# An adaptive-LayerNorm attention and FFN block on eight cores: rows of x contiguous by group, and a new sequence of loads and calls

**Trace summary.** The page is one execution under the profiler, slowest core; times in us unless marked ns, Lnnn a source line. Parts: engine busy times, 40 slices in busy tenths (PEclk is TensorE's granted clock), DMA queues, the critical chain, the costliest instruction groups (busy, mean ns, idle before and its releaser), DMA issues.

```text
span 105.5 us, 2109 instructions; the slowest of 8 cores (101.6 to 105.5 us)
## 1 busy us (share of the span) xinstructions
PE 85.4 (81%) x780; PEld 71.1 (67%) x780; DVE 76.7 (73%) x182; ACT 60.0 (57%) x106; POOL 67.0 (64%) x74
## 2 busy tenths in 40 slices
PE   0019996789999999499999999733599999999970
PEld 0019994487499988287888788622476988878850
DVE  0404859999988999796398568799999997522741
ACT  4030995399959899670453255791274555596200
POOL 7140503999879589609588994989372230999930
PEclk9999999999999999975999999999557999999997
DMA  3899999899981000000000000000000000000022
GB/s 81 198 278 179 193 365 411 256 318 336 364 289 56 3 0 6 0 0 0 0 0 3 6 0 6 0 0 0 0 0 9 0 0 0 0 0 6 0 98 101
DMA packets 5246, 9.40 MB, mean 89 GB/s; under 512 B 370, under 2 KB 2802, under 8 KB 5236
## 3 DMA queue, kind: packets, MB, share of 16 engines
q1 hardware_dynamic: 5236, 9.27, 29.1%
HBM read 8.74 MB, written 0.52 MB: 88 GB/s over the span
## 4 chain that ended last, share of the span: by engine, by line
PE 39%; DVE 31%; DMA 10%; POOL 7%; issue 5%; ACT 3%; SPq 3%; DVEq 0%; ACTq 0%
DMA x_sb<-in_x 10%; PE bank L1218 8%; PE bank L1351 5%; PE bank L1352 5%; DVE stats L705 3%; PE bank L1370 3%; PE bank L1372 3%; DVE neg L743 2%; DVE rot L734 2%; POOL n_lo L367 2%; DVE neg L736 2%; DVE k_pre L756 2%; PE bank L1143 2%; DVE n_hi L719 2%; PE bank L1173 2%
## 5 line engine op out<-in xcount | busy, mean ns | idle before, releaser
L1173 PE MATMUL bank<-wa_hi,n_hi 128*128 128x256 f16 x56 | 15.3, 273 | 0.8 <-POOL n_lo L367 0.5
L1177 PE MATMUL bank<-wa_hi,n_lo 128*128 128x256 f16 x56 | 15.3, 272 | 0.0
L1175 PE MATMUL bank<-wa_lo,n_hi 128*128 128x256 f16 x56 | 15.3, 272 | 0.0
L361 POOL TENSOR_TENSOR rot<-rot,neg 128x512 f32<-128x512 f32 x10 | 13.7, 1383 | 2.0 <-DVE neg L736 2.0
L1351 PE MATMUL bank<-n_hi,w 128*128 128x256 f16 x64 | 14.4, 276 | 0.3 <-issue 0.2
L1352 PE MATMUL bank<-n_lo,w 128*128 128x256 f16 x64 | 14.4, 275 | 0.0
L351 POOL TENSOR_TENSOR rstd<-var_s,minus_half 128x4 f32<-128x4 f32 (+1 forms) x5 | 6.6, 1322 | 11.7 <-DVE var_s L714 11.6
L1218 PE MATMUL bank<-k_pre,n 128*128 128x256 f32 x48 | 12.7, 420 | 0.0
L413 POOL TENSOR_TENSOR hid_lo<-n 128x512 f16<-128x512 f32 x7 | 8.3, 1217 | 6.2 <-ACT n L615 6.2
L584 ACT ACTIVATE n<-x_sb,offset,rstd 128x256 f32<-128x256 f32 x16 | 8.5, 591 | 5.9 <-POOL offset L355 5.9
L367 POOL TENSOR_TENSOR n_lo<-o,n_hi 128x512 f16<-128x512 f32 x7 | 8.2, 1191 | 5.2 <-DVE n_hi L719 5.2
(11 more groups left out here) (144 smaller groups left out, 226.1 us busy)
## 6 DMA issues: line engine op xcount, KB each, us to landing
x_sb<-in_x SPq DMA_DIRECT2D x8, 256.0 KB, 9.0
wmod<-in_w_mod_b SPq DMA_DIRECT2D x1, 1024.0 KB, 9.8
wf<-in_w_up SPq DMA_DIRECT2D x1, 1024.0 KB, 12.8
wf<-in_w_gate SPq DMA_DIRECT2D x1, 1024.0 KB, 15.0
wf<-in_w_down SPq DMA_DIRECT2D x1, 1024.0 KB, 16.5
wa<-in_w_vqg SPq DMA_DIRECT2D x1, 768.0 KB, 11.7
wmod<-in_w_mod_a SPq DMA_DIRECT2D x1, 512.0 KB, 5.8
wa<-in_w_k SPq DMA_DIRECT2D x1, 256.0 KB, 7.8
```

The source lines that it names most:

```text
L361: nc.gpsimd.tensor_tensor(pairs(rot[:, u % 2]), pairs(rot[:, u % 2]), pairs(neg[:, u % 2])[:, :, ::-1], ALU.add)\
L1173: nc.tensor.matmul(dst[:, s], n1_hi[:, g, c, toks], wa_hi[:, c, cols], start=s == 0 and c == 0, stop=False, skip_group_check=True)
L1175: nc.tensor.matmul(dst[:, s], n1_hi[:, g, c, toks], wa_lo[:, c, cols], start=False, stop=False, skip_group_check=True)
L1177: nc.tensor.matmul(dst[:, s], n1_lo[:, g, c, toks], wa_hi[:, c, cols], start=False, stop=False, skip_group_check=True)
```

**Starting point.**

| what | value |
|---|---|
| time, median of 3 runs | 107.76 us (106.89 to 107.88) |
| profiled execution: its own time | 107.24 us |
| profiled execution: span of the slowest core | 105.5 us (cores 101.6 to 105.5) |
| busy: TensorE, VectorE, GpSimd, ScalarE | 85.4, 76.7, 67.0, 60.0 us |
| mean granted TensorE clock of the profiled core | 0.946 |
| chain that ended last: TensorE, VectorE, DMA, GpSimd | 39%, 31%, 10%, 7% of the span |

**Computes.**

```python
mod = (silu(c) @ wmod).reshape(2, 6, 1, 256)
sa, ca, ga, sb, cb, gb = (mod[:, n] for n in range(6))
ga, gb = (sign(g) * maximum(abs(g), 0.25) for g in (ga, gb))      # sign(0) = 1
h = layernorm(x) * (1 + ca) + sa
q, k = elu(rope(h @ Wq.T + bq)) + 1, elu(rope(h @ Wk.T + bk)) + 1     # per head
v, g = h @ Wv.T + bv, sigmoid(h @ Wg.T + bg)
# S, Z: sums of k v^T and of k over all chunks up to and with the token's own
x = x + ga * ((g * (q S) / (q Z + 1e-6)) @ Wo.T + bo)
h = layernorm(x) * (1 + cb) + sb
# wu, wg, wd = ternary(W) = clip(round(W / mean|W|), -1, 1) * mean|W|
x = x + gb * ((silu(h @ wu.T) * (h @ wg.T)) @ wd.T)
```

**Change tried.** The rows of x lie in DRAM as one block of 256 KB for each group, 2 KB for each partition; before, a partition's rows of all groups lay side by side, so that a group's load read 2 KB out of every 16 KB. The list of loads and the lists of calls on GpSimd, ScalarE, VectorE and TensorE have a new sequence. No operation is added or removed. The diff, with stretches left out:

```diff
@@ -292,29 +292,29 @@
                 sp.dma_start(ba[::BIAS_ROWS // 2], b_attn.broadcast_to([2, 4 * D])).then_inc(s_ba, 16)
             def load_x(g):
-                sp.dma_start(x_sb[:, tiles(g)], x[:, tiles(g)]).then_inc(x_loaded[g], 16)
+                sp.dma_start(x_sb[:, tiles(g)], x[g].rearrange("p (s d) -> p s d", s=TILES)).then_inc(x_loaded[g], 16)
             chunked = lambda w: w.rearrange("(c p) n -> p c n", p=P)
-            load_x(ORDER[0])
-            sp.dma_start(small[:], small_t).then_inc(s_small, 16)
-            sp.dma_start(wmod[:, :, 0:2 * D], chunked(w_mod_a)).then_inc(s_wmod_a, 16)
-            load_x(ORDER[1])
             load_x(ORDER[2])
             load_biases()
+            sp.dma_start(small[:], small_t).then_inc(s_small, 16)
+            load_x(ORDER[0])
+            load_x(ORDER[1])
+            sp.dma_start(wmod[:, :, 0:2 * D], chunked(w_mod_a)).then_inc(s_wmod_a, 16)
             sp.dma_start(wa32[:, :, K], chunked(w_k)).then_inc(s_wk, 16)
             load_x(ORDER[3])
             load_x(ORDER[4])
             sp.dma_start(wa32[:, :, D:4 * D], chunked(w_vqg)).then_inc(s_wvqg, 16)
-            sp.dma_start(rope[:], rope_t).then_inc(s_rope, 16)
             load_x(ORDER[5])
             load_x(ORDER[6])
+            sp.dma_start(rope[:], rope_t).then_inc(s_rope, 16)
             sp.dma_start(wmod[:, :, 2 * D:6 * D], chunked(w_mod_b)).then_inc(s_wmod_b, 16)
+            sp.dma_start(wf32[:, 0].rearrange("p (c e) -> p c e", c=DC), chunked(w_up)).then_inc(s_wf[0], 16)
+            load_x(ORDER[7])
+            sp.dma_start(wf32[:, 1].rearrange("p (c e) -> p c e", c=DC), chunked(w_gate)).then_inc(s_wf[1], 16)
+            sp.dma_start(mask[:], mask_t).then_inc(s_mask, 16)
             sp.dma_start(wo32[:], chunked(w_out)).then_inc(s_wo, 16)
             sp.dma_start(bo_rows[:], b_out.broadcast_to([P, D])).then_inc(s_wo, 16)
-            sp.dma_start(wf32[:, 0].rearrange("p (c e) -> p c e", c=DC), chunked(w_up)).then_inc(s_wf[0], 16)
-            sp.dma_start(mask[:], mask_t).then_inc(s_mask, 16)
-            load_x(ORDER[7])
-            sp.dma_start(wf32[:, 1].rearrange("p (c e) -> p c e", c=DC), chunked(w_gate)).then_inc(s_wf[1], 16)
             sp.dma_start(wf32[:, 2].rearrange("p (e d) -> p e d", e=EC), w_down.rearrange("(e p) d -> p e d", p=P)).then_inc(s_wf[2], 16)
@@ -423,34 +423,34 @@
             norm_factors(1)
             norm_factors(2)
             norm_low(1)
+            norm_factors(3)
             norm_low(2)
             add_rope(0)
-            norm_factors(3)
             norm_low(3)
+            add_rope(1)
+            add_rope(2)
             norm_low(4)
-            add_rope(1)
-            output_weights()
-            add_rope(2)
+            norm_low(5)
             add_rope(3)
-            norm_low(5)
-            norm_low(6)
             norm_factors(4)
             add_rope(4)
...
@@ -620,79 +620,79 @@
...
+            bias_high()
             condition()
             normalise(0)
-            bias_high()
             key_weights_high()
-            modulate_first(0)
             normalise(1)
             normalise(2)
+            modulate_first(0)
             modulate_first(1)
+            normalise(3)
+            weights_high()
             modulate_first(2)
-            normalise(3)
             normalise(4)
-            weights_high()
+            normalise(5)
             modulate_first(3)
+            value_bias()
+            modulate_first(4)
             exp(0)
-            modulate_first(4)
...
+            exp(9)
+            down_gates()
             values(1)
-            exp(9)
+            output_high()
             attention_high(0, 0)
+            queries(1)
             attention_high(0, 1)
             ternary(1)
+            ternary(2)
             gate_tanh(1)
-            queries(1)
-            load_silu()
-            ternary(2)
             attention_high(1, 0)
             attention_high(1, 1)
...
             modulate(0)
             ternary(3)
             silu(0, 0)
...
-            silu(0, 3)
-            silu(1, 0)
             hidden_high(0, 1)
             hidden_high(0, 2)
+            silu(1, 0)
             silu(1, 1)
+            load_silu()
             hidden_high(0, 3)
             hidden_high(1, 0)
...
@@ -971,79 +971,79 @@
...
-            condition()
+            bias_low()
             tile_stats(0)
             mean_var(0)
             tile_stats(1)
             tile_stats(2)
+            condition()
             mean_var(1)
+            key_weights_low()
+            spread_condition()
+            tile_stats(3)
+            tile_stats(4)
             modulation()
+            mean_var(2)
             spread_shift()
-            key_weights_low()
-            tile_stats(3)
             norm_high(0)
-            spread_condition()
-            tile_stats(4)
-            mean_var(2)
-            bias_low()
             norm_high(1)
-            norm_high(2)
-            rotate(0)
             tile_stats(5)
             tile_stats(6)
             mean_var(3)
             weights_low(0)
+            weights_low(1)
+            norm_high(2)
+            rotate(0)
+            norm_high(3)
             cut_above(0)
-            weights_low(1)
+            rotate(1)
             elu_one(0)
-            norm_high(3)
+            rotate(2)
+            cut_above(1)
...
             mean_var(4)
-            elu_one(2)
             cut_above(3)
-            norm_high(5)
-            norm_high(6)
-            rotate(4)
+            value_weights()
             elu_one(3)
-            value_weights()
+            second_columns()
             rotate(5)
             cut_above(4)
             add_abs()
-            second_columns()
+            gate_signs()
+            elu_one(4)
             scales()
-            elu_one(4)
             clip(1)
+            norm_high(6)
             norm_high(7)
...
@@ -1058,24 +1058,24 @@
...
             silu_gate(1, 0)
             silu_gate(1, 1)
+            compare(4)
             silu_gate(1, 2)
             silu_gate(1, 3)
+            split_last()
             gate_first()
-            split_last()
             finish(0)
             finish(1)
...
@@ -1375,35 +1375,35 @@
...
+            keep_busy(6)
             mod_columns(0)
             turn_rows(0)
-            keep_busy(6)
             turn_rows(1)
+            sum_value_bias()
             turn_rows(2)
             project_unit(0, "k")
-            sum_value_bias()
+            turn_rows(3)
             project_unit(1, "k")
-            turn_rows(3)
             turn_rows(4)
             project_unit(2, "k")
+            turn_rows(5)
+            mod_columns(1)
+            sum_prefix(0)
+            project_unit(6, "k")
+            project_unit(6, "q")
             gate_row()
-            turn_rows(5)
+            project_unit(3, "k")
+            sum_prefix(1)
+            turn_rows(6)
+            project_unit(4, "k")
             project_values(0)
-            project_unit(6, "k")
-            turn_rows(6)
-            sum_prefix(0)
-            mod_columns(1)
-            project_unit(6, "q")
-            project_unit(3, "k")
-            project_gate(0)
-            project_unit(4, "k")
-            sum_prefix(1)
             mean_magnitudes()
             turn_rows(7)
+            turn_queries(0)
             sum_kv(0)
             sum_prefix(2)
-            turn_queries(0)
             project_unit(5, "k")
+            project_gate(0)
             project_unit(7, "k")
             project_unit(7, "q")
             sum_prefix(3)
@@ -1411,28 +1411,28 @@
             sum_prefix(5)
             numerator_states(0)
             prefix_state()
+            numerator(0)
             project_values(1)
-            numerator(0)
-            sum_kv(1)
-            project_gate(1)
             turn_output(0, 0)
             turn_output(0, 1)
+            sum_kv(1)
+            turn_queries(1)
             project_output(0, 0)
-            turn_queries(1)
             project_output(0, 1)
+            project_gate(1)
             numerator_states(1)
             numerator(1)
             turn_output(1, 0)
+            turn_norm(0, 0)
             turn_output(1, 1)
-            turn_norm(0, 0)
             turn_norm(0, 1)
             project_output(1, 0)
             project_output(1, 1)
             up_gate(0, 0)
             up_gate(0, 1)
+            up_gate(0, 2)
...
@@ -1441,8 +1441,8 @@
             down(0, 0)
             down(0, 1)
             down(0, 2)
+            down(1, 0)
             down(0, 3)
-            down(1, 0)
             down(1, 1)
             down(1, 2)
             down(1, 3)
@@ -1477,7 +1477,7 @@
         valid[:, :first // P] = 1.0
         own = slice(first // P, (first + OWN) // P)
         arrays = {
-            "x": rows.reshape(SLOTS, P, D).transpose(1, 0, 2),
+            "x": rows.reshape(GROUPS, TILES, P, D).transpose(0, 2, 1, 3).reshape(GROUPS, P, TILES * D),
```

(115 more changed lines are left out.)

**Estimate beforehand.** The prediction took order as the limit: fixed lists waiting for one another, on top of TensorE work busy for most of the span. +1.0 - 1.2 - 0.9 - 0.5 = -1.6 us gave 106.2 us, range 103.3 to 108.9.

**Outcome.** New time over old: 1.0111, so slower.

| | median | range |
|---|---|---|
| before | 107.16 us | 106.33 to 109.08 (20 runs) |
| after | 108.06 us | 107.55 to 108.59 (20 runs) |
| ratio | 1.0111 | 95% interval 1.0091 to 1.0131 |

What follows compares the result with a forecast made beforehand.

Steps and rivals of the forecast that it cites:

- Front: Start of the kernel: first projection some 3 us later, partly offset by bias work split ahead of it; net 1.0 us lost.
- Second modulation columns: Middle: VectorE makes these columns earlier in its list, against TensorE's 1.5 us wait for them; 1.2 us gained.
- Gate projection in the gap: Before the second own group is turned: its gate projection moves into TensorE's 2.9 us wait; 0.9 us gained.
- 0.5 us of clock: Behind the gap at 70 to 75 us: a shorter gap may save part of the half-clock stretch; 0.5 us gained.
- Layout of x: Loads of x: the new layout was taken as worth 0.
- The other side: TensorE idle 4 us before the first projection, then half clock costs 2.5 us: 108.9 us; chance of over 1% slower 0.28.

**Why the prediction was wrong.**

**Main cause.** The new sequence of the last quarter, from the second LayerNorm on (the tail), costs about 1.4 us: with that tail alone put back, the changed kernel fell from 108.06 us (1.011 of the kernel before) to 106.59 us (0.998 of it). In it, one VectorE call is enough to make a loss of that size: with `compare(4)`, a ternary cut of the down weights, moved late in the kernel before and nothing else changed, the time rose from 107.3 to 108.6 us (interval of the ratio 1.002 to 1.029), and TensorE waited 1.5 us for it ahead of the down projection (1.0 us in the changed kernel, on every core).

In the changed kernel putting this call back alone gave nothing (108.01 us), since ScalarE's new order there releases in one row the splits by which GpSimd takes the low float16 part off the hidden values, and beside them the compare takes 3.7 us instead of 2.04, in its old place as in the new. With the first splits moved away from it as well, the compare had its 2.03 us again, but then the normalisation of the second LayerNorm met a split (1.69 us instead of 0.73). Only with VectorE's whole tail in its old order did the stretch from the first up product to the first down product fall from 16.1 to 15.25 us, on three cores; before it was 14.8 to 15.1.

**The step that failed: the sum stopped before the tail.** The forecast added the front (+1.0), two waits in the middle (-1.2 and -0.9) and the clock (-0.5), and gave the moves behind the first up product no term and no reason for that. On the slowest core the new kernel was in fact 0.6 us ahead at the first up product (79.2 against 79.8 us), and then took 16.0 to 16.5 us to the first down product in place of 14.8 to 15.1. With 1.4 us for the tail in the sum, and nothing for the gap and the clock (the second step that failed, below), it comes to +1.2 us, and the sign turns.

**Front: 1.0 us lost.** The first projection was forecast 3 us later and came 3.4 us later; the modulation columns, which it waits for, began 3.0 us later. The delay was right, the price was not. With loads and first calls put back in the changed kernel the time was 108.11 us, the same: the price is 0 there. Some 2 of the 3 us turned into waits: with the front back TensorE idled 2.8 to 3.4 us from the first projection to the end of the prefix sums, in place of 1.1. Where the rest went was not isolated.

**Second modulation columns, 1.2 us gained.** TensorE's wait of 1.5 us for these columns is gone, and so is that of 1.3 us for the bias; a new one of 1.0 us for a key group came in the prefix sums. From the first projection to the end of the prefix sums the cores took 39.2 to 40.6 us in place of 42.2 to 45.3. Part of that is clock: before, the four late cores showed a mean granted clock of 0.66 over 5 us behind one of these waits; after, all cores showed 1.00 from 25 to 70 us. This paid for the late front. But with the old tail put back, the new layout, front and middle together came to 106.59 us (0.994 to 1.003 of the kernel before), and the new layout alone to 106.48 us (0.976 to 0.998): no gain of the new front and middle beyond that of the layout is shown.

**Gate projection in the gap, 0.9 us gained, and 0.5 us of clock.** The gate projection was to fill TensorE's wait for the attention output. The products did move: TensorE was busy 2.13 us of 70 to 75 us instead of 1.18. But they filled a wait whose end is set by VectorE, and it went only from 2.9 to 2.7 us, with another of 0.3 us new ahead of it. From the end of the prefix state to the first up product every core took 18.8 us in place of 18.4, so that 0.4 us were lost where 1.4 had been forecast as gained. The half clock behind the gap stood (0.51 against 0.50 on the profiled cores).

**Layout of x, worth 0.** With the layout alone the kernel took 106.48 us against 107.44, interval 0.2 to 2.4% faster. The changed kernel without it was not run. In the traces its effect is this: the load of the fourth group landed at 11.2 to 13.5 us on all cores, where before it had landed at 14.3 to 14.7 us on the four cores that ended last, and TensorE waited at most 0.65 us for the bias, which VectorE splits behind that group's statistics (before 1.25 us on those four). Why the loads land more evenly stays open, and each kernel has one traced execution.

**The other side, 108.9 us by the clock.** The rival said that TensorE, idle ahead of the modulation columns, would then run 5 us at half clock, 2.5 us lost. The time came near it, by another cause. The half clock came: three cores showed 0.50 from 10 to 20 us, and by the start of one product after another seven cores ran the first 8 to 11 products of the first projection at half pace, about 1 us lost. But it did not reach the end: with the front put back all eight cores showed 0.968 or more as their mean over the span, at most 4 such products were left, and the time stayed at 108.11 us.

**What to carry to other kernels.**

When fixed lists are rearranged, follow every producer to its consumer through the end of the kernel, and not only those in the stretches where the page shows waits: a wait that has slack before shows nowhere, and a 2 us call moved behind two short ones can use all of it up. Price a VectorE call by what GpSimd does beside it (here 2.04 or 3.7 us for the same two instructions), so put long VectorE calls where GpSimd is idle, and look at the engine that releases GpSimd's work as well as at the call. A gap that is filled with other work gives time back only if its end comes earlier or the work left a stretch that was the limit.

**What the runs showed of the hardware that was not expected.**

- The same two VectorE instructions on 128x1024 elements took 0.75 and 1.29 us with GpSimd idle and 1.39 to 1.66 and 2.06 us beside its 128x512 splits, in four kernels; the splits went from 1.16 to as much as 2.14 us. The normalisation of two 128x256 tiles, with only one wide input, went from 0.73 to 1.69 us beside one split, all of it in the first tile (0.40 to 1.37 us).
- The granted clock in the records and the pace of TensorE did not always agree. In the changed kernel core 5 showed 1.00 from 10 to 25 us, but its first projection ran at half the pace of the next:

```profile
20.23 0.42 PE L1173 MATMUL bank<-wa_hi,n_hi 128*128 128x256 f16 x1
20.44 0.42 PE L1175 MATMUL bank<-wa_lo,n_hi 128*128 128x256 f16 x1
...
23.02 0.27 PE L1173 MATMUL bank<-wa_hi,n_hi 128*128 128x256 f16 x1
23.13 0.27 PE L1175 MATMUL bank<-wa_lo,n_hi 128*128 128x256 f16 x1
```

  One product starts each 0.21 us, then each 0.11 us. Core 0, whose record shows 0.50 from 10 to 20 us, had the same 0.42 us. Here the pace of the products was the closer reading.
- A short wait of TensorE can cost more than its length. On the four late cores of the kernel before, a wait of 1.25 or 1.5 us was followed by a stretch at a mean granted clock of 0.66 over 5 us; eight products took 3.55 us there, 1.99 us on a core at full clock. It did not always follow: cores 0, 2 and 5 had the same wait of 1.5 us and showed 1.00 behind it.
- Over the cores of the profiled execution the kernel before spread by 3.9 us (101.6 to 105.5), the changed one by 0.7 us (105.2 to 105.9); in 20 executions the changed one spread by 0.6 to 2.2 us. A profile of one core alone would have said before was anywhere from 4% faster to equal.
